# A two-block Flamingo layer on one core: the group loop written out, and the hand-over between two phases rearranged

## The chip, the cores and the metric

One Trainium2 chip, one of its cores. The time is device microseconds of one execution of the whole program. The median of three runs of the kernel before is 1810.36 us (1810.17 to 1814.83). All five engines of the core work side by side, each through its own list of instructions in order; they meet only at semaphores.

## The reference, cut to what matters

The input is x (2 batches, 2048 rows, 512 columns); ctx_1024 gives 77 context rows per batch.

```
x = x + tanh(g_xattn[0]) * attention_0(layernorm(x), ctx)      # one head, softmax over 77 context rows
x = x + tanh(g_ffn[0])   * ternary_ffn(layernorm(x))           # 512 -> 2048, exact GELU, rms norm, 2048 -> 512
x = x + tanh(g_xattn[1]) * attention_1(layernorm(x), ctx)      # 16 heads of 32, Wq, Wkv, Wout
x = x + tanh(g_ffn[1])   * nvfp4_ffn(layernorm(x))             # x and the hidden state are quantised to 4-bit
                                                               # codes with an e4m3 scale per 16 elements
```

The nvfp4 layer is gate and up products (512 -> 2048), silu(gate) * up, the quantisation of that hidden state, and the down product (2048 -> 512). "Codes" below are the quantised values.

## The kernel before, in words

**Groups and stages.** The 4096 rows are worked on in GROUPS = 8 groups of 512 rows, a group being TILES = 4 tiles of 128 rows, all by one hand-ordered software pipeline. A group goes through stage 1 (the first norm and attention, and the norm of the ternary layer), the ternary layer ("up", "down"), stage 3 (the second attention) and stage 4 (the nvfp4 layer). Two phases alternate:

- phase_a(g3, g1) has STEPS = 26 steps n. `attend(g3, n)` does the second attention of group g3: 16 score blocks (4 tiles by 4 chunks of 4 heads), one per step n = 0 to 15. A block is scores on TensorE (into bank 4 or 5), the negated maximum on VectorE (nm3, L913), four exponentials on ScalarE (L534), transposes on TensorE (L1234, banks 6 and 7), a split of the result into two fp16 parts (ScalarE L525, VectorE L918), and the product with the values. Per tile follow the normalised result (on3, L907), its transposes (bank 3, L1242), a split (L542, L928), the output product with w_o (bank 3) and the new state x3 (L935) with its statistics. In the same steps `stage1(g1, n)` does stage 1 of the next group.
- phase_b(g, s4) has SLOTS slots s. It does the ternary layer of group g (up products, two GELUs and a square on ScalarE, a split on GpSimd at L425, DMA transposes, down products), the norm and the queries of group g for its attention, and beside them the whole stage 4 of group s4.

The order is phase_a(None, 0), phase_b(0, None), and then for each g: phase_a(g, g+1), phase_b(g+1, g). The last is phase_a(7, None), with a tail that does stage 4 of group 7. Each of the engines' programs has the six middle rounds inside a hardware loop (`Fori`), and writes out what comes before and after.

**Stage 4 by instructions.** Norm 4 is done for two tiles at a time: statistics, `norm_stats(4, ...)` (L693, L699), the root on GpSimd (`root4`, L406), `x4` (L855), then `quant_x4` in five parts: 0 the block maxima (L825), 1 the block scales (L787 to L805), 2 the scaling (L830), 3 the codes (L834 to L844), 4 codes times scales (L849). The result goes by one DMA transpose (`turn_x`, SyncE) into xqt. 16 units (`gate_up` on TensorE in banks 4 and 5, `tanh4` on ScalarE, `hidden` on VectorE at L867 and L871) fill the hidden state, four units to a tile; `quant4` quantises it in the same five parts, `turn_h` transposes it into hqt, `down4` is 16 products into bank 7, `out4` (L884) adds it to x3, and SyncE stores two tiles at a time.

**What the written order fixes.** START1 holds the steps at which the tiles of stage 1 begin, and VAR2_AT, NORM2_AT, T2_AT and UP_AT (the first three up products) follow from it. VAR4_AT and X4_STEPS place the statistics and the quantisation of the first two tiles' state. In phase_b POST_AT places down4 (one slot later) and out4 (two slots later), QUANT_AT the parts of quant4, and SLOT_NORM1 the first norm of the next group (`norm1`: four statistics L685, a root on GpSimd L401, four L717). An instruction that waits holds everything behind it on its engine.

**GpSimd's order.** In phase_a it does the root for norm 2 (L412) and root4 for tiles 0 and 1; in phase_b it does root4 for tiles 2 and 3 first, then the 16 splits, with the two roots for the rms norm between them, then the roots for norm 3 and for the next norm 1.

Of the kernel before, what the change touches and what calls it, by code (L numbers as in the profile page):

```python
# [27 lines left out]
KF = F // P  # L28
# [16 lines left out]
START1 = (1, 2, 7, 8)  # L45
# [4 lines left out]
VAR4_AT = TILES * NC + 3  # L50
# [11 lines left out]
SLOT_NORM1 = SLOT_Q + 2  # L62
# [5 lines left out]
POST_AT = {TILE_AT[t] + (10 if t < TILES - 1 else 7): t for t in range(TILES)}  # L68
SLOTS = max([SLOT_Q + NC] + [s + 2 for s in POST_AT]) + 1
# [9 lines left out]
DVE_STEPS = 141  # L79
# [4 lines left out]
def build(nc, x, ctx_t, ctx_n, mask, gates, s_in_r, w0, w0_t, b0_c, w_up_t, w_dn_t, wq, bq_c, wkv, bk_c,  # L84
          bv_r, wout, bout_r, gate_w, up_w, down_w, out):
    with ExitStack() as ctx:
# [54 lines left out]
        def f32_at(at, n):  # L141
# [12 lines left out]
              for i in range(2)]  # L154
# [7 lines left out]
               for i in range(2)]  # L162
# [44 lines left out]
                 "wmax_part wmax_all pe_passed dve_passed piece_read piece_codes wt_done sp_passed tanh_done").split()  # L207
# [39 lines left out]
        def _(sp):  # L247
# [58 lines left out]
            def turn_ht(g, t):  # L306
                done = ("ht_even", "ht_odd")[t % 2]
                for i, made in enumerate(("hh", "hl")):
                    want(sp, made, g, CHUNKS * (t + 1))
                    sp.sem_inc(sm["sp_passed"])  # L310
                    if t >= 2 and i == 0:
                        want(sp, "dn", g, t - 1)
                        sp.sem_inc(sm["sp_passed"])
                    sp.dma_start_transpose(ht[i][:, t % 2], hn[i][:, t % 2]).then_inc(sg[done], 16)
# [16 lines left out]
            def turn_x(g, h):  # L331
# [3 lines left out]
                sp.sem_inc(sm["sp_passed"])  # L335
# [3 lines left out]
            def turn_h(g, t):  # L339
# [3 lines left out]
                sp.sem_inc(sm["sp_passed"])  # L343
# [25 lines left out]
            with sp.Fori(0, GROUPS - 2) as g:  # L369
                turns(g, g + 1, g + 2)  # L370
            turns(GROUPS - 2, GROUPS - 1, None)
            turns(GROUPS - 1, None, None)
# [6 lines left out]
        def _(pool):  # L379
# [36 lines left out]
            def phase_b(g, s4, g1):  # L416
                if s4 is not None:
                    root4(s4, 1)
                for s in range(UP_SLOTS):
# [13 lines left out]
                if g1 is not None:  # L433
                    root(1, g1)

            root(1, 0)
# [3 lines left out]
            phase_b(0, None, 1)  # L440
            with pool.Fori(0, GROUPS - 2) as g:
                phase_a(g, g + 1)
                phase_b(g + 1, g, g + 2)
            g = GROUPS - 1
            phase_a(g - 1, g)
            phase_b(g, g - 1, None)
# [7 lines left out]
        def _(act):  # L454
# [111 lines left out]
            with act.Fori(0, GROUPS - 2) as g:  # L566
# [3 lines left out]
            phase_a(g - 1, g)  # L570
            phase_b(g, g - 1)
# [8 lines left out]
        def _(dve):  # L580
            eng = nc.vector
            steps = [0, 0]

            def done(ins):

                steps[1] += 1
                ins.then_inc(sm["dve_step"], 1)

            def settle():
                dve.wait_ge(sm["dve_step"], steps[0] + steps[1])  # L590
# [96 lines left out]
            def norm_stats(stage, g, tiles=range(TILES)):  # L687
# [3 lines left out]
                dve.sem_inc(sm["dve_passed"])  # L691
# [34 lines left out]
            def norm1(g):  # L726
                want(dve, "xin", g)
                for t in range(TILES):
                    tile_stats(1, g, xin, t)
                norm_stats(1, g)  # L730
                norm(1, g, xin)

            def stage1(g, n):

                if (u := tile1_at(n, 1)) is not None:
# [146 lines left out]
            def out4(g, t):  # L882
                want(dve, "dn4", g, t + 1)
                eng.scalar_tensor_tensor(x3[:, t, :], bank[7][:, :], kd[:, :], x3[:, t, :], ALU.mult,  # L884
# [68 lines left out]
            def phase_b(g, s4, g1):  # L953
                if s4 is not None:
                    norm_stats(4, s4, (2, 3))
                for s in range(SLOTS):
# [21 lines left out]
                    if s == SLOT_NORM1 and g1 is not None:  # L978
                        norm1(g1)
# [3 lines left out]
                    else:  # L983
# [9 lines left out]
                        if s - 2 in POST_AT:  # L993
                            out4(s4, POST_AT[s - 2])

# [7 lines left out]
            norm1(0)  # L1003
# [30 lines left out]
            phase_b(0, None, 1)  # L1034
            dve.wait_ge(sm["piece_read"], len(FP4_PIECES))
            dve.wait_ge(sm["wt_done"], WT_DONE)
            pro = steps[1]
            with dve.Fori(0, GROUPS - 2) as g:
                steps[0], steps[1] = g * DVE_STEPS + pro, 0
                phase_a(g, g + 1)  # L1040
                phase_b(g + 1, g, g + 2)
# [290 lines left out]
```

## Time and profile before

| | |
|---|---|
| median of three runs | 1810.36 us |
| profiled execution, its own time | 1809.43 us |
| its span | 1807.6 us |
| VectorE busy | 1422.8 us, 79% |
| TensorE busy | 1353.0 us, 75% |
| ScalarE busy | 692.1 us, 38% |
| GpSimd busy | 240.5 us, 13% |
| mean granted TensorE clock | 0.905 of full |

The span is the part of the execution between the first and the last instruction of the profile; 1.83 us of the execution's time lie around it. The span has a prologue (weights, quantisation of the weights, the first group's stage 1 and ternary layer) up to 288.5 us, seven rounds of phase_a and phase_b of 191 to 197 us each, and from 1653.6 us the last attention and the tail. No engine is busy throughout; which wait ends last changes along a round.

### The profile page before, as it was taken

The page shows a single profiled execution, that of the slowest core. Times are in us where ns is not written, and L with a number is a line of the kernel's source. Part 1 is how long each engine was busy: PE and PEld are TensorE (multiplying, and loading weights), DVE is VectorE, ACT ScalarE, POOL GpSimd, SP SyncE. Part 2 cuts the span into 40 slices and gives each one's busy share as a digit, 9 for nine tenths or more (in the row PEclk, how much of TensorE's full clock was granted, in tenths as well). Part 3 has the DMA queues.
Part 4 walks back from the last instruction along what each step waited for, and adds up shares of the span by engine and source line. Part 5 has one row for each costly group of instructions (what it writes and reads, how often), then busy time and mean ns, then how long its engine had stood idle before and what let it go on. Part 6 is the DMA issues. An engine that isn't in the chain of part 4 may idle for free.

```text
span 1807.6 us, 24307 instructions
## 1 busy us (share of the span) xinstructions
PE 1353.0 (75%) x8120; PEld 699.1 (39%) x8120; DVE 1422.8 (79%) x2437; ACT 692.1 (38%) x2105; POOL 240.5 (13%) x197
## 2 busy tenths in 40 slices
PE   5044747799787978698778978797879886988663
PEld 3021315344453436343533345343634453434321
DVE  6988896878787687778687878768778878786695
ACT  2113206451464227432645146422734164425210
POOL 1002200131003200230013100320013001310000
PEclk9556868899899989999889999999989999999888
DMA  9165761042102320141004210232023200420011
GB/s 350 66 238 156 193 143 36 7 88 63 44 1 61 68 59 14 35 87 53 26 7 88 60 48 1 61 68 59 14 35 73 68 25 7 88 59 24 7 29 47
DMA packets 267433, 120.08 MB, mean 66 GB/s; under 512 B 244090, under 2 KB 244602, under 8 KB 265750
## 3 DMA queue, kind: packets, MB, share of 16 engines
q1 hardware_dynamic: 267286, 118.27, 25.7%
q8 instruction: 75, 1.23, 0.3%
q14 instruction: 72, 0.59, 0.1%
HBM read 49.04 MB, written 8.39 MB: 32 GB/s over the span
## 4 chain that ended last, share of the span: by engine, by line
issue 43%; DVE 26%; PE 21%; DMA 3%; ACT 3%; SPq 2%; POOL 2%; POOLq 0%; DVEq 0%; ACTq 0%
PE bank L1074 15%; PE bank L1163 5%; DVE amax L825 2%; DVE pair L834 2%; DVE th L867 2%; DVE hid L830 2%; SPq L303 1%; ACT region L534 1%; DMA hqt<-pair 1%; DVE pair L842 1%; DVE pair L849 1%; DVE hid L871 1%; DVE pair L844 1%; DVE sc L796 1%; DVE stats L685 1%
## 5 line engine op out<-in xcount | busy, mean ns | idle before, releaser
L1163 PE MATMUL bank<-w_dn,region 128*128 128x512 fp8e4 x1024 | 243.1, 386 | 36.8 <-DMA region<-region 36.8
L1074 PE MATMUL bank<-w_up,xt 128*128 128x512 fp8e4 x1024 | 245.6, 388 | 32.8 <-ACT region L498 17.5
L1074 PE MATMUL bank<-w_gate,xqt 128*128 128x512 bf16 x512 | 147.2, 415 | 127.9 <-DVE th L867 84.1
L507 ACT ACTIVATE th<-bank,half_cg 128x512 f32<-128x512 f32 x128 | 88.0, 687 | 347.4 <-PE bank L1074 347.4
L425 POOL TENSOR_TENSOR region<-g,region 128x512 f16<-128x512 f32 x128 | 177.8, 1394 | 298.9 <-ACT region L498 291.1
L867 DVE SCALAR_TENSOR_TENSOR th<-th,bank 128x512 f32<-128x512 f32 x128 | 87.6, 685 | 133.5 <-ACT th L507 133.5
L534 ACT ACTIVATE region<-bank,nm 128x77 f32<-128x77 f32 x512 | 160.2, 346 | 67.6 <-DVE nm L913 67.6
L1074 PE MATMUL bank<-w_down,hqt 128*128 128x512 bf16 x512 | 132.4, 418 | 56.2 <-DMA hqt<-pair 56.2
L495 ACT ACTIVATE g<-bank 128x512 f32<-128x512 f32 x128 | 76.4, 597 | 245.4 <-PE bank L1074 186.3
L1163 PEld LDWEIGHTS bank<-w_dn,region 128*128 128x128 f16 x1024 | 101.1, 99 | 162.4 <-issue 45.1
L1074 PEld LDWEIGHTS bank<-w_up,xt 128*128 128x128 f16 x1024 | 101.2, 100 | 161.5 <-issue 51.8
L1074 PE MATMUL bank<-w_gup,xqt 128*128 128x512 bf16 x512 | 143.6, 407 | 0.0
L1111 PE MATMUL bank<-ident,region 128*128 128x128 f32 x384 | 61.8, 301 | 100.9 <-DVE region L717 85.0
L1074 PEld LDWEIGHTS bank<-w_gate,xqt 128*128 128x128 bf16 x512 | 48.3, 103 | 207.2 <-DVE th L867 106.6
L472 ACT ACTIVATE xt<-bank 128x512 f16<-128x512 f32 x96 | 55.3, 599 | 179.4 <-PE bank L1111 179.4
L534 ACT ACTIVATION_READ_ACCUMULATOR region<-bank,nm 128x1 f32 x512 | 116.7, 228 | 0.0
L913 DVE TENSOR_REDUCE nm<-bank 128x4 f32<-128x308 f32 x128 | 59.8, 472 | 66.7 <-PE bank L1074 55.0
L1074 PEld LDWEIGHTS bank<-w_down,hqt 128*128 128x128 bf16 x512 | 53.4, 106 | 131.8 <-issue 51.8
L1074 PE MATMUL bank<-w_o,region 128*128 128x512 f16 x384 | 94.8, 400 | 9.2 <-DVE region L928 9.1
L1074 PE MATMUL bank<-keys,region 128*128 128x308 f16 x384 | 75.6, 309 | 32.4 <-ACT region L534 22.5
L1111 PEld LDWEIGHTS bank<-ident,region 128*128 128x128 f32 x384 | 49.5, 155 | 112.9 <-issue 73.3
L525 ACT ACTIVATE region<-bank 77x512 f16<-77x512 f32 x128 | 78.2, 611 | 38.3 <-PE bank L1234 38.3
(206 smaller groups left out, 2469.8 us busy)
## 6 DMA issues: line engine op xcount, KB each, us to landing
xin<-in_x SPq DMA_DIRECT2D x16, 512.0 KB, 4.0
out_x<-x SPq DMA_DIRECT2D x16, 512.0 KB, 3.0
region<-in_w_up_t SPq DMA_DIRECT2D x1, 4096.0 KB, 12.8
hid<-in_gate_w SPq DMA_DIRECT2D x4, 1024.0 KB, 5.3
x<-in_gate_w SPq DMA_DIRECT2D x4, 1024.0 KB, 6.3
hid<-in_up_w SPq DMA_DIRECT2D x4, 1024.0 KB, 5.2
x<-in_up_w SPq DMA_DIRECT2D x4, 1024.0 KB, 5.6
hid<-in_down_w SPq DMA_DIRECT2D x4, 1024.0 KB, 4.8
```

The source lines that it names most:

```text
L425: eng.tensor_tensor(hn[1][:, t % 2, ns], g32[:, s % 2, :], hn[0][:, t % 2, ns], ALU.subtract).then_inc(sg["hl"], 1)
L472: eng.activation(xt[0][:, :, t * P:(t + 1) * P], bank[t % 2][:, :].rearrange("p (k t) -> p k t", k=KD), ACT.Copy).then_inc(sg[f"xh{stage}" ...
L495: eng.activation(g32[:, s % 2, :], bank[s % 2][:, :], ACT.Gelu).then_inc(sg["g32"], 1)
L507: eng.activation(th[:, u % 2, :], bank[4][:, :], ACT.Tanh, scale=half_cg[:, :]).then_inc(sg["th"], 1)
L525: eng.activation(pt3[0][0:M, m % 2], bank[6 + m % 2][0:M, :].rearrange("p (h t) -> p h t", h=HC), ACT.Copy).then_inc(sg["p3h"], 1)
L534: last = eng.activation(p3[:, n % 2, j, :], bank[4 + n % 2][:, j * M:(j + 1) * M], ACT.Exp, bias=nm3[:, n % 2, j:j + 1], accum_out=rs3[:, ...
L825: done(eng.tensor_reduce(peaks, blocks, AX.X, ALU.max, apply_absolute_value=True))
L867: eng.scalar_tensor_tensor(th[:, u % 2, :], th[:, u % 2, :], 1.0, bank[4][:, :], ALU.add, ALU.mult).then_inc(sg["hg"], 1)
L913: eng.tensor_reduce(nm3[:, n % 2, :], bank[4 + n % 2][:, 0:HC * M].rearrange("p (h m) -> p h m", h=HC), AX.X, ALU.max, negate=True).then_i ...
L1074: last = mm(out, lhs, rhs, start=(n == 0), stop=(n == len(pairs) - 1))
L1111: last = tr(bank[t % 2][:, k * P:(k + 1) * P], xn[:, t, k * P:(k + 1) * P], ident[:, :])
L1163: last = mm(bank[2 + t % 2][:, :], ht[i][:, t % 2, f, :], w_dn[:, f, :], start=(f == 0 and i == 0), stop=(f == KF - 1 and i == 1))
```

## The change

- The loop is gone: on every engine the rounds are written out. With it go the increments of four semaphores that nothing waits for (pe_passed, dve_passed, sp_passed), and VectorE's register sum in `settle`.
- The last tile's down4 and out4 leave phase_b. They are at step 2 (TensorE) and step 4 (VectorE) of the following phase_a, and use bank 3 instead of bank 7. The attention's TensorE waits are adapted: step t = 0 waits for one query split at a time (ql, c + 1) instead of all four.
- quant4's last tile: part 3 in slot 28 and part 4 in slot 29, where both were in slot 28. out4 of tile 2 is in slot 31 (was 28). SLOTS is 32 (was 33).
- norm1 of the next group leaves slot 29 of phase_b: its statistics are at steps 0 and 1 of phase_a, the four L717 at step 2. START1 is (3, 4, 9, 10), was (1, 2, 7, 8), so VAR2_AT is 17, NORM2_AT 19, T2_AT 20 and 21, UP_AT 22 to 24 (two later each). Its root on GpSimd moves to the head of phase_a.
- VAR4_AT is 17 (was 19): x4 and the parts of quant_x4 are at steps 19 (x4, 0, 1), 20 (2), 21 (3), 22 (4), where they were at 21 to 24. STEPS stays 26.
- GpSimd's second root4 comes after the first two splits (ROOT4_AFTER = 1).

```diff
-START1 = (1, 2, 7, 8)
+START1 = (3, 4, 9, 10)
+STATS1_AT = {0: (0, 1), 1: (2, 3)}
+NORM1_AT = 2
+LATE_DOWN, LATE_OUT = 2, 4
-VAR4_AT = TILES * NC + 3
+VAR4_AT = TILES * NC + 1
+ROOT4_AFTER = 1
...
-POST_AT = {TILE_AT[t] + (10 if t < TILES - 1 else 7): t for t in range(TILES)}
+QUANT_AT[TILE_AT[-1] + 5], QUANT_AT[TILE_AT[-1] + 6] = (TILES - 1, (3,)), (TILES - 1, (4,))
+DOWN4_AT = {TILE_AT[t] + 11: t for t in range(TILES - 1)}
+OUT4_AT = {TILE_AT[0] + 12: 0, TILE_AT[1] + 12: 1, SLOT_Q + NC: 2}
...
 GpSimd, phase_a:
+                    root(1, g1)
                     want(pool, "var2", g1)
...
 GpSimd, phase_b:
-                if s4 is not None:
-                    root4(s4, 1)
...
                     eng.tensor_tensor(hn[1][:, t % 2, ns], g32[:, s % 2, :], ...)
+                    if s4 is not None and s == ROOT4_AFTER:
+                        root4(s4, 1)
...
 VectorE, stage1:
+                if n in STATS1_AT:
+                    if n == 0:
+                        want(dve, "xin", g)
+                    for t in STATS1_AT[n]:
+                        tile_stats(1, g, xin, t)
+                    if STATS1_AT[n][-1] == TILES - 1:
+                        norm_stats(1, g)
+                if n == NORM1_AT:
+                    norm(1, g, xin)
...
 VectorE, phase_a:
                     attend(g3, n)
+                    if g3 and n == LATE_OUT:
+                        out4(g3 - 1, TILES - 1, 3)
...
 TensorE, attend:
-                    if n == 0:
-                        want(pe, "ql", g)
+                    if t == 0:
+                        want(pe, "ql", g, c + 1)
...
 TensorE, phase_a:
+                    if g3 and n == LATE_DOWN:
+                        down4(g3 - 1, TILES - 1, 3)
...
 each engine:
-            with dve.Fori(0, GROUPS - 2) as g:
+            for g in range(GROUPS - 1):
```

## Rows read from the trace of the kernel before

**Rows 1.** Waits, all engines: engine, line, released by: total us, times, longest.
```profile
DVE nm L913 <- issue: 11.6, 5, 2.6
```

**Rows 2.** VectorE in order of time, two hand-overs: start, us, engine, line [idle before].
```profile
873.22 0.75 DVE L884 SCALAR_TENSOR_TENSOR x<-bank,kd,x 128x512 f32<-128x512 f32 x1 [3.05 <-PE bank L1074]
876.19 0.86 DVE L913 TENSOR_REDUCE nm<-bank 128x4 f32<-128x308 f32 x2 [2.22 <-issue]
878.83 0.48 DVE L913 TENSOR_REDUCE nm<-bank 128x4 f32<-128x308 f32 x1 [1.78 <-PE bank L1074]
...
1652.94 0.75 DVE L884 SCALAR_TENSOR_TENSOR x<-bank,kd,x 128x512 f32<-128x512 f32 x1 [6.44 <-PE bank L1074]
1653.61 0.86 DVE L913 TENSOR_REDUCE nm<-bank 128x4 f32<-128x308 f32 x2
1656.24 0.48 DVE L913 TENSOR_REDUCE nm<-bank 128x4 f32<-128x308 f32 x1 [1.77 <-PE bank L1074]
```

**Rows 3.** TensorE in order of time, the same two hand-overs.
```profile
866.60 6.58 PE L1074 MATMUL bank<-w_down,hqt 128*128 128x512 bf16 x16 [4.86 <-DMA hqt<-pair]
873.02 0.56 PE L1074 MATMUL bank<-keys,region 128*128 128x308 f16 x3
...
1647.81 5.10 PE L1074 MATMUL bank<-w_down,hqt 128*128 128x512 bf16 x16 [4.46 <-DMA hqt<-pair]
1652.74 0.56 PE L1074 MATMUL bank<-keys,region 128*128 128x308 f16 x3
```

**Rows 4.** VectorE ahead of the first hand-over.
```profile
860.32 1.23 DVE L849 TENSOR_TENSOR pair<-pair,sc_b 128x2048 bf16<-128x2048 f16 x1
...
862.13 0.68 DVE L976 TENSOR_TENSOR region<-region 128x512 f16<-128x512 f32 x1
862.73 2.46 DVE L685 BATCH_NORM_STATS2 stats<-xin 128x6 f32<-128x512 f32 x4
...
867.05 1.92 DVE L717 TENSOR_SCALAR region<-xin,mv,rstd 128x512 f32<-128x512 f32 x4 [1.12 <-POOL rstd L401]
```

**Rows 5.** VectorE over the last steps of a phase_a.
```profile
913.38 0.69 DVE L907 TENSOR_TENSOR acc<-bank,rr 128x512 f32<-128x512 f32 x1
...
925.34 0.75 DVE L935 SCALAR_TENSOR_TENSOR x<-bank,tg,xb 128x512 f32<-128x512 f32 x1 [2.35 <-PE bank L1074]
...
927.92 0.99 DVE L855 TENSOR_SCALAR xb<-x,mv,rstd 128x512 f32<-128x512 f32 x2
...
938.38 0.75 DVE L935 SCALAR_TENSOR_TENSOR x<-bank,tg,xb 128x512 f32<-128x512 f32 x1 [2.38 <-PE bank L1074]
...
941.75 2.66 DVE L855 TENSOR_SCALAR xb<-x,mv,rstd 128x512 f32<-128x512 f32 x2 [0.81 <-POOL rstd L406]
```

**Rows 6.** TensorE in the same steps.
```profile
920.89 4.19 PE L1074 MATMUL bank<-w_o,region 128*128 128x512 f16 x12 [0.51 <-DVE region L928]
...
928.15 1.89 PE L1074 MATMUL bank<-w_up,xt 128*128 128x512 fp8e4 x8 [1.98 <-DVE xt L723]
...
935.37 2.75 PE L1074 MATMUL bank<-w_o,region 128*128 128x512 f16 x12
```

**Rows 7.** GpSimd in the same steps.
```profile
913.55 1.64 POOL L412 TENSOR_TENSOR sdev<-ve,powers 128x8 f32<-128x8 f32 x1 [46.54 <-DVE ve L699]
...
941.02 0.69 POOL L406 TENSOR_TENSOR rstd<-ve,powers 128x2 f32<-128x2 f32 x1 [19.05 <-DVE ve L699]
941.69 3.74 POOL L425 TENSOR_TENSOR region<-g,region 128x512 f16<-128x512 f32 x3
```

**Rows 8.** Instructions by line: busy us, mean ns | idle before, released by.
```profile
L495 ACT ACTIVATE g<-bank 128x512 f32<-128x512 f32 x128 | 76.4, 597 | 245.4 <-PE bank L1074 186.3 <-POOL region L425 58.5
```

**Rows 9.** VectorE at the first phase_a of the rounds.
```profile
279.71 2.47 DVE L685 BATCH_NORM_STATS2 stats<-xin 128x6 f32<-128x512 f32 x4 [5.25 <-DMA xin<-in_x]
...
291.61 0.48 DVE L913 TENSOR_REDUCE nm<-bank 128x4 f32<-128x308 f32 x1 [1.64 <-PE bank L1074]
```

**Rows 10.** VectorE at the end of the last attention.
```profile
1711.02 0.69 DVE L867 SCALAR_TENSOR_TENSOR th<-th,bank 128x512 f32<-128x512 f32 x1 [3.71 <-ACT th L507]
```

More of the change, by code:

```diff
@@ L367, in turns @@
                 store(g, 1)
[L369 to L372, printed above, removed]
+            for g in range(GROUPS):
+                turns(g, g + 1 if g + 1 < GROUPS else None, g + 2 if g + 2 < GROUPS else None)
             want(sp, "stored", GROUPS - 1)
@@ L439, in _ @@
             eng.partition_all_reduce(red[:, 2:5], wmax[:, :], P, RMAX).then_inc(sm["wsum_all"], 1)
-            phase_b(0, None, 1)
-            with pool.Fori(0, GROUPS - 2) as g:
+            phase_b(0, None)
+            for g in range(GROUPS - 1):
                 phase_a(g, g + 1)
-                phase_b(g + 1, g, g + 2)
+                phase_b(g + 1, g)
             g = GROUPS - 1
-            phase_a(g - 1, g)
-            phase_b(g, g - 1, None)
             phase_a(g, None)
@@ L565, in _ @@
             phase_b(0, None)
-            with act.Fori(0, GROUPS - 2) as g:
+            for g in range(GROUPS - 1):
                 phase_a(g, g + 1)
@@ L880, in quant4, with out4 @@
                 quantise(buf[:, :], h_sc[:, :], h_g[:, :], parts, sg["hq"])
-            def out4(g, t):
+            def out4(g, t, b=7):
                 want(dve, "dn4", g, t + 1)
-                eng.scalar_tensor_tensor(x3[:, t, :], bank[7][:, :], kd[:, :], x3[:, t, :], ALU.mult,
+                eng.scalar_tensor_tensor(x3[:, t, :], bank[b][:, :], kd[:, :], x3[:, t, :], ALU.mult,
                                          ALU.add).then_inc(sg["out4"], 1)
@@ L1033, in _ @@
             scalar(kd[:, :], inv[:, 2:3], tg[:, 3:4], ALU.mult)
-            phase_b(0, None, 1)
+            phase_b(0, None)
             dve.wait_ge(sm["piece_read"], len(FP4_PIECES))
             dve.wait_ge(sm["wt_done"], WT_DONE)
-            pro = steps[1]
-            with dve.Fori(0, GROUPS - 2) as g:
-                steps[0], steps[1] = g * DVE_STEPS + pro, 0
+            for g in range(GROUPS - 1):
                 phase_a(g, g + 1)
-                phase_b(g + 1, g, g + 2)
-                assert steps[1] == DVE_STEPS, steps[1]
-            steps[0], steps[1] = (GROUPS - 2) * DVE_STEPS + pro, 0
+                phase_b(g + 1, g)
             g = GROUPS - 1
-            phase_a(g - 1, g)
-            phase_b(g, g - 1, None)
             phase_a(g, None)
@@ L1179, in gate_up, with down4 @@
                     last.then_inc(sg["gate" if i == 0 else "gu"], 1)
-            def down4(g, t):
-                want(pe, *(("out4", g, t) if t else ("p3l", g)))
+            def down4(g, t, b=7):
+                if b == 7:
+                    want(pe, *(("out4", g, t) if t else ("p3l", g)))
+                else:
+                    want(pe, "qh", g + 1)
                 want(pe, "hqt", g, 16 * (t + 1))
-                product(bank[7][:, :], [(hqt[:, k, :], w_down[:, k, :]) for k in range(KF)]).then_inc(sg["dn4"], 1)
+                product(bank[b][:, :], [(hqt[:, k, :], w_down[:, k, :]) for k in range(KF)]).then_inc(sg["dn4"], 1)
             def query(g, c):
@@ L1232, in attend @@
                         want(pe, "p3l", g, m - 1)
+                    elif m == 1 and g:
+                        want(pe, "out4", g - 1, TILES - 1)
                     for j in range(HC):
@@ L1240, in attend @@
                         want(pe, "x3", g, t)
+                    elif g:
+                        want(pe, "out4", g - 1)
                     for k in range(KD):
@@ L1282, in _ @@
             pe.wait_ge(sm["wt_done"], WT_DONE)
-            with pe.Fori(0, GROUPS - 2) as g:
+            for g in range(GROUPS - 1):
                 phase_a(g, g + 1)
```

49 lines of the change are left out of this document (13 added, 36 removed).

## Prediction

> **What bounds the kernel now.** I read the waits of all engines first, then VectorE in order of time over one hand-over from phase_b to phase_a, TensorE and GpSimd beside it, and last the end of a phase_a. The page's shares (VectorE 79%, TensorE 75%) name no single bound. In a phase_a VectorE is busy except for a few waits; in phase_b TensorE and VectorE take turns. The time that nobody uses lies at two places, and the change touches both.
>
> The first is the hand-over. The codes of the last tile are finished at 860.32 + 1.23 = 861.55 [rows 4]. TensorE then idles 4.86 us for their transpose, multiplies from 866.60 to 873.02, and only then begins the attention's scores [rows 3]. VectorE meanwhile does the next group's norm 1 (862.73 to 869), waits 3.05 us for that product, and then 2.22 us more for nothing but its own instructions ("issue") [rows 2]. There are five such issue waits, 11.6 us in all [rows 1], one for each of the five turns back of the loop. Where the rounds are already written out (1652.94) the first reduce follows out4 without one [rows 2].
>
> The second is the end of phase_a: VectorE waits 2.35 and 2.38 us for the output products (x3 of tiles 2 and 3) and 0.81 us for GpSimd's root [rows 5]. The output product's transposes and the product itself stand behind up products in TensorE's list [rows 6].
>
> **The hand-over, part by part.** I measure from the start of the late down product to step 2's reduce (nm3 of block 2), since both before and after nothing of the attention can run past it.
> - Before, in a looped round: 866.60 to 878.83 = 12.2 us. Written out: 1647.81 to 1656.24 = 8.4 us [rows 2, 3].
> - After: the codes come one query split later, because part 4 now stands behind it: 0.6 us (862.13 to 862.73) [rows 4]. The transpose is unchanged. Scores of blocks 0 and 1 go in ahead of the product. Then the product D, then block 2's scores and its reduce, 0.75 (the three products take 0.56, a fourth follows) [rows 3].
> - D took 6.4 us at 866.60 and 4.9 at 1647.81 [rows 3]; at the rate of 12 products in 2.75 [rows 6] it would be 3.5. I take 5.0: TensorE still idles some 4 us ahead of it, as in both measured cases.
> - Looped: 12.2 - 0.6 - 5.0 - 0.75 = **5.9 us gained** (4.5 to 7.4). Written out: 8.4 - 0.6 - 4.9 - 0.75 = **2.15**.
>
> What does VectorE do meanwhile? Two query splits, out4 of tile 2, two reduces, four statistics and the aggregates: 1.2 + 0.7 + 0.9 + 2.5 + 0.8 = 6 us, against the 10 us of transpose and product. So the statistics of norm 1 are hidden there, and so are the loop's 2.3 us: **the straight line and the late product are not two gains that add up**; 11.6 of the 29.5 us that five looped hand-overs give come from either. Not hidden are the four L717 at step 2 (1.92, [rows 4]) and out4 at step 4 (0.75, [rows 2]). They stand ahead of reduces that ScalarE's exponentials wait for, but VectorE has idle time between its reduces here (1.78 at step 2 before [rows 2]). I charge 0.5 us (0 to 2.6). If the product's wait ever became shorter than 6 us, the statistics would cost up to 4.
>
> Moved along at no cost: SyncE's store of tiles 2 and 3 waits for out4 at step 4, and the next user of that buffer is x3 at step 9. ScalarE's load of its table for the exponentials lies in TensorE's wait. out4 of tile 2, three slots later, frees bank 7, which nobody needs before step 3.
>
> **The end of phase_a.** Before, VectorE goes from on3 at 913.38 to x4 of tiles 2 and 3 at 941.75: 28.4 us [rows 5], of which 5.5 are the three waits and 22.8 work. After:
> - The same work, and 1.4 us that come from earlier steps, since norm 2 is two steps later (a statistics and the aggregates). It is only moved, so the comparison is with 28.4 + 1.4 = 29.8.
> - x4 of tiles 0 and 1 now stands at step 19, two steps behind norm 2's variance, while GpSimd does L412 (1.64) and then root4 (0.7) [rows 7]; VectorE has 1.6 us to do in between. Wait: 0.85.
> - The waits of 2.35 and 2.38 go: x3 of tile 2 is covered by x4 and the scales. But nothing is left for step 23. VectorE's last split for the up products is followed on TensorE by an up product, 1.7 (1.89 less overlap), and the output product, 2.95 (2.75 for twelve, one more follows) [rows 6]. Wait: 4.7.
> - root4 for tiles 2 and 3 now waits for two splits. The second of them needs the second up product (1.7 behind the output product), the two GELUs (0.6 each, [rows 8]), and 1.2 on GpSimd (3.74 for three), then the root, 0.7 [rows 7]: x4 starts 4.9 us behind the output product. Without this edit it would be 2.1 + 0.8. Its price is about 2.1 us, a wait of 2.8 where 0.81 stood.
> - Against it stands what x4 itself takes: 2.66 for two, beside GpSimd's 3.74 us of three splits begun 0.06 us earlier, where the pair for tiles 0 and 1 takes 0.99 [rows 5, 7]. With two of the splits already done I take 1.1 back.
>
> Sum: 22.8 + 1.4 - 1.1 + 0.85 + 4.7 + 2.8 = 31.5 against 29.8: **1.7 us lost**. The output product took 4.19 in one place and 2.75 in the other [rows 6]; TensorE has little to do ahead of it after the change, so I add 0.8. Lost: 2.5 (-0.5 to 8).
>
> The skill has a rule on the shared port: the Trainium skill, "SBUF — State Buffer", section "Who interferes with whom", says that an exclusive lock lets one of VectorE's two-port operations or GpSimd run at a time, and the later one blocks until the other has finished. The 2.66 for two L855 fits it [rows 5]. By the rule alone the moved splits would give back all of 1.67 us where I take 1.1; it speaks for the edit, yet it says nothing of what the root then waits for.
>
> That ScalarE waited 58.5 us for the first split [rows 8] I count as nothing: the phase_b behind it starts with VectorE's hidden units, which follow x4 and its parts.
>
> **The rest.** The first attention: norm 1 with its wait for x leaves the way (279.71, after 5.25 us idle) [rows 9]. Step 2's reduce was at 291.61; with blocks 0 and 1 right behind the last query it comes at about 284: 7.6 gained, 3.0 given back (0.5 + 2.5). The last attention has no stage 1 beside it: 2.15 gained, and the first L867 of the tail, which waited 3.71 us for gates that waited for x's codes [rows 10], finds them done, since the codes are finished two steps earlier. Prologue: the first block maxima lie beside norm 1's root, 0.7.
>
> Looped rounds: 5 x (-5.9 + 0.5 + 2.5) = -14.5. The sixth, written out: -2.15 + 3.0 = +0.85. First: -4.6. Last: -2.15 - 3.7 = -5.85. Prologue: -0.7. Together **-24.8 us**. The profiled execution took 1809.43 (span 1807.6 and 1.83 around it), 0.93 below the median, so: 1810.36 - 24.8 = 1785.5, rounded to **1785**.
>
> **Rivals.**
> - *The tail of phase_a costs nothing.* For it: waits of 2.35, 2.38 and 0.81 vanish, and GpSimd is out of VectorE's way. Against: nothing fills step 23. Then six rounds keep 2.5 us more: 1785 - 15 = 1770. Chance 0.22.
> - *Phase_a is VectorE's, so what is moved in is paid in full.* 2.6 instead of 0.5 in six rounds: +13, and D at 6.4, +1.4 in five: 1785 + 13 + 7 = 1805, just past 0.3%. For it: VectorE has few idle stretches after step 5. Against: idle time at steps 2 to 4. Chance 0.09 for a time within 0.3%, counted with lesser mixtures.
> - *Slower: the end of phase_a falls to the 1.2 GHz level.* TensorE has almost nothing to do in steps 20 and 21. If the up product, the output product and the next up product all ran at the lower level, they would cost some 1.7 + 2.0 + 1.7 more, and the split and root behind them too: 5.4 more than the 4.7 and 2.8 above. With the 0.8 already in it, the tail loses 1.7 + 5.4 = 7.1 a round, 4.6 more than forecast, in six rounds 28: 1813. It decides from 24.8 / 6 = 4.1 us a round on. For it: 4.19 at 920.89 [rows 6]. Against: 2.75 at 935.37, behind two up products at the full rate. Chance 0.03.
> - *The straight line does not remove the issue waits* (instructions are fetched as slowly in a row). Against: the written-out hand-over has none [rows 2]. Even so they would lie in the product's wait: less than 2 us in all. It changes nothing.
>
> My forecast keeps 0.66. A measurement of this kernel tells about 0.3%, 5.4 us, from no change. Faster by more: 0.92; within: 0.05; slower: 0.03. The range that holds 8 in 10 takes in the first rival nearly whole and half of the second: 1768 to 1800.
>
> **What would show it.** Right: step 2's reduce 10 to 12 us behind the late codes in every round; no reduce waiting for "issue"; L717 of norm 1 right after that reduce; a wait of L935 of tile 3 near 4.7 us and of the last L855 pair near 2.8 where 2.38 and 0.81 stood; the tail's first L867 without 3.71. Wrong: a late product above 7 us, waits of ScalarE's exponentials at steps 3 to 6 that were not there, or output products above 4 us in each round.

## The result, and the profile after

The changed kernel takes 1832.78 us (median of 7 runs, 1830.8 to 1835.2) against 1811.41 for the one before (7 runs beside it): ratio 1.0106, 95% interval 1.0087 to 1.0124. It is **slower** by 1.1%, where 1785 and faster was forecast. The profiled execution took 1830.9 (span 1828.7, mean granted clock 0.874 against 0.905).

The hand-over did what was forecast. VectorE, one round (start, us, engine, line, [idle before]):

```profile
875.96 0.47 DVE L906 TENSOR_REDUCE nm<-bank 128x4 f32<-128x308 f32 x1
...
877.91 1.27 DVE L677 BATCH_NORM_STATS2 stats<-xin 128x6 f32<-128x512 f32 x2
...
883.58 0.48 DVE L906 TENSOR_REDUCE nm<-bank 128x4 f32<-128x308 f32 x1 [3.77 <-PE bank L1060]
```

and TensorE beside it:

```profile
878.11 4.91 PE L1060 MATMUL bank<-w_down,hqt 128*128 128x512 bf16 x16 [3.71 <-DMA hqt<-pair]
882.86 0.56 PE L1060 MATMUL bank<-keys,region 128*128 128x308 f16 x3
```

From the start of the late product to step 2's reduce: 883.58 - 878.11 = 5.47 us, where it was 12.2 [rows 2, 3]; the forecast was 5.75, with 5.0 from the product's start to the next one's, and that is 4.75 here (882.86 - 878.11). Norm 1's statistics lie ahead of the wait, hidden, and no reduce waits for "issue" any more.

Most of the time went at the end of phase_a. VectorE from on3 of tile 2, to be laid beside [rows 5]:

```profile
918.97 0.67 DVE L900 TENSOR_TENSOR acc<-bank,rr 128x512 f32<-128x512 f32 x1
...
926.27 1.00 DVE L848 TENSOR_SCALAR xb<-x,mv,rstd 128x512 f32<-128x512 f32 x2 [0.94 <-POOL rstd L404]
...
931.70 1.92 DVE L708 TENSOR_SCALAR region<-xin,mv,rn 128x512 f32<-128x512 f32 x4
...
938.42 1.28 DVE L714 TENSOR_TENSOR xt<-bank,xt 128x512 f16<-128x512 f32 x2
...
948.83 0.75 DVE L928 SCALAR_TENSOR_TENSOR x<-bank,tg,xb 128x512 f32<-128x512 f32 x1 [6.27 <-PE bank L1060]
...
953.56 1.82 DVE L848 TENSOR_SCALAR xb<-x,mv,rstd 128x512 f32<-128x512 f32 x2 [2.77 <-POOL rstd L404]
...
956.97 1.13 DVE L783 TENSOR_SCALAR ex<-sc 128x64 f32<-128x64 f32 x1
```

TensorE in the same steps and at the start of phase_b, beside [rows 6]:

```profile
925.39 4.31 PE L1060 MATMUL bank<-w_o,region 128*128 128x512 f16 x12 [0.42 <-DVE region L921]
...
939.25 1.94 PE L1097 MATMUL bank<-ident,region 128*128 128x128 f32 x8 [3.15 <-DVE xt L714]
942.61 3.37 PE L1060 MATMUL bank<-w_up,xt 128*128 128x512 fp8e4 x8 [1.42 <-DVE xt L714]
945.82 2.75 PE L1060 MATMUL bank<-w_o,region 128*128 128x512 f16 x12
...
952.08 1.03 PE L1060 MATMUL bank<-w_gate,xqt 128*128 128x512 bf16 x4
...
963.59 1.89 PE L1060 MATMUL bank<-w_gate,xqt 128*128 128x512 bf16 x4 [7.90 <-DVE th L860]
...
966.98 3.15 PE L1060 MATMUL bank<-w_up,xt 128*128 128x512 fp8e4 x8
```

The same two units of gates in the kernel before:

```profile
943.78 1.89 PE L1074 MATMUL bank<-w_gate,xqt 128*128 128x512 bf16 x4 [5.44 <-DMA xqt<-pair]
...
952.62 1.04 PE L1074 MATMUL bank<-w_gate,xqt 128*128 128x512 bf16 x4 [3.29 <-DVE th L867]
```

And the two stretches of the changed kernel as windows (window, its length; busy time of PE, PEld, DVE, ACT, POOL; granted clock; DMA share, GB/s):

```profile
919.00:953.60 34.60, 23.60 (x138) 12.81 (x139) 23.46 (x58) 10.65 (x20) 5.34 (x6) 0.75 0.04 8
953.60:972.50 18.90, 11.00 (x38) 4.24 (x37) 12.18 (x22) 5.61 (x13) 3.36 (x3) 0.73 0.40 67
```

Read: the first up product begins 23.6 us behind on3 of tile 2, where it began 14.8 us behind it (928.15 - 913.38) [rows 5, 6]; it takes 3.37 instead of 1.89; tile 3's output product, whose own input was there by 940.3, stands behind it. The granted clock is 0.75, so for about half of this stretch TensorE ran at 1.2 GHz (the other level is 2.4). At the start of phase_b the lower level has changed places. Before, the first unit's four gate products took 1.89 and the second unit's 1.04; now the first take 1.03 and the second 1.89, in all the rounds that have a phase_b behind them, and the second unit is the one that VectorE waits for.

Cut at five events, one round of every version reads as follows (us; D is the start of the tile-3 down product). The cuts come from rows like those above: step 2's reduce, on3 of tile 2, x4 of tiles 2 and 3, the third hidden unit behind it, the next D. One round of each version is shown; rounds of one version differ by up to 3.6 us in one column.

```
                              D->step 2  ->on3(2)  ->x4(2,3)  ->3rd unit  ->next D   round
before                           12.23     34.55     28.37      16.83      105.82   197.80
after                             5.47     35.39     34.59      18.91      105.42   199.78
straight line alone               9.26     34.25     26.87      15.90      104.92   191.20
 + stage 1 two steps later        8.51     35.26     32.74      19.01      105.38   200.90
 + late product (norm 1 in b)     6.43     33.91     26.71      16.73      107.36   191.14
   + root behind two splits       5.39     33.92     28.41      15.06      106.94   189.72
   + codes at step 19             6.40     33.90     32.44      18.15      107.37   198.26
   + both                         6.59     33.93     32.28      17.46      107.75   198.01
after, root first                 5.71     35.39     32.75      18.42      105.70   197.97
after, codes at step 21           5.68     35.39     33.38      17.91      105.65   198.01
after, both old                   5.75     35.39     32.05      18.99      105.77   197.95
```

The five looped rounds of before last 194.6 to 197.8 (mean 196.1); the one shown is the longest, a little above the 191 to 197 given for the rounds above. Means are safer than single rounds. Over these five rounds, before and after, the five columns are 11.8 and 5.6, 34.4 and 35.4, 27.5 and 34.8, 16.8 and 18.4, 105.6 and 105.7; the round is 196.1 and 199.9.

### The profile page after: what moved, and what is told of

It is laid out like the page before. It is cut to its first block, busy times and chain, and to the rows that moved or that the text cites. A ratio compares the mean times of both kernels' runs of the same rounds, so it can differ in the third digit from the quotient of the medians.

```text
span 1828.7 us, 22472 instructions
## 1 busy us (share of the span) xinstructions
PE 1380.1 (75%) x8120; PEld 710.9 (39%) x8120; DVE 1415.7 (77%) x2437; ACT 694.9 (38%) x2105; POOL 240.6 (13%) x197
## 4 chain that ended last, share of the span: by engine, by line
DVE 42%; PE 38%; issue 6%; ACT 6%; DMA 4%; SPq 2%; POOL 2%; DVEq 0%; POOLq 0%; ACTq 0%
PE bank L1060 28%; PE bank L1147 6%; DVE amax L818 4%; DVE hid L823 3%; DVE pair L827 3%; ACT region L528 3%; DVE th L860 2%; DMA hqt<-pair 2%; DVE stats L677 2%; PE bank L1223 2%; PE bank L1097 2%; DVE sr L793 2%; DVE region L708 2%; DVE pair L835 2%; DVE hid L864 1%
## 5 line engine op out<-in xcount | busy, mean ns | idle before, releaser
L1060 PE MATMUL bank<-w_up,xt 128*128 128x512 fp8e4 x1024 | 257.7, 403 | 15.9 <-DVE xt L714 11.3
L1097 PE MATMUL bank<-ident,region 128*128 128x128 f32 x384 | 70.1, 330 | 137.4 <-DVE region L708 98.9
L1097 PEld LDWEIGHTS bank<-ident,region 128*128 128x128 f32 x384 | 55.1, 171 | 154.2 <-issue 100.8
L1060 PE MATMUL bank<-w_o,region 128*128 128x512 f16 x384 | 102.2, 422 | 6.6 <-DVE region L921 6.6
L1060 PE MATMUL bank<-xt,w_q 128*128 128x512 f16 x384 | 87.1, 385 | 1.4 <-DVE xt L714 1.4
```

Of the source, the lines that this page charges most:

```text
L1060: last = mm(out, lhs, rhs, start=(n == 0), stop=(n == len(pairs) - 1))
L1097: last = tr(bank[t % 2][:, k * P:(k + 1) * P], xn[:, t, k * P:(k + 1) * P], ident[:, :])
```

## The experiments

All are the kernel before or after with the edit shown; each was timed beside the kernel before (4 to 10 runs each). A ratio is that of the times to the kernel before, with its 95% interval in brackets.

**The straight line alone.** Kernel before.

```
-            with dve.Fori(0, GROUPS - 2) as g:      (and so on every engine)
+            for g in range(GROUPS - 2):
```

> The kernel before with its loop written out on every engine and nothing else changed. What I forecast for this part: the five issue waits of VectorE's reduce (11.6 us in all) go, because the written-out hand-over has none. Expected 1799 to 1800. Rival: a long program is fetched more slowly than a loop, and the straight line itself is what makes the changed kernel slow; then 1811 or more.

Measured 1793.98, ratio 0.9908 [0.9887, 0.9929]. That is 5 us below the expectation. The issue waits are gone, and the hand-over shown is 3.0 us shorter. Over the five rounds the mean goes from 196.1 to 192.0 us: 2.9 in the hand-over (11.8 to 8.9), 0.7 at the end of phase_a (in the round shown the granted clock there is 0.98, before 0.92), 0.5 in the last column, and nothing at the start of phase_b (16.8 and 16.9; the 15.90 in the table is the shortest of its rounds).

**The changed kernel with GpSimd's root first, with the codes at step 21, and with both.**

```
-VAR4_AT = TILES * NC + 1
+VAR4_AT = TILES * NC + 3
...
+                if s4 is not None:          (head of GpSimd's phase_b)
+                    root4(s4, 1)
-                    if s4 is not None and s == ROOT4_AFTER:
-                        root4(s4, 1)
```

> The changed kernel with GpSimd's second root ahead of the splits again. Theory: the root behind two splits holds x4 of tiles 2 and 3 for 2 us a round (wait 2.77 instead of 0.81), and TensorE then idles for 7.9 us ahead of the second gate product and falls to the lower clock level, 2 us more. So 2 to 4 us less in each of seven rounds: 1833 - 14 to 28 = 1805 to 1819. Rival: the root ahead brings back GpSimd's lock on x4 (2.66 for the pair instead of 1.82), so the edit is neutral: 1828 to 1833.

> The changed kernel with the state's statistics and code pieces back at steps 19 and 21 to 24. Theory: x4, the block maxima and the scales (4.6 us of VectorE) at step 19 stand ahead of norm 2, so everything that TensorE waits for comes later, it has almost nothing to do for 20 us and runs at 0.75 of its clock. With them behind norm 2 the wait of 6.3 us for x3 of tile 3 is filled again: 4 to 5 us less a round, 1833 - 30 = 1803 (1798 to 1812). Rival: the two steps by which stage 1 is later do the harm, whatever the codes do: 1825 to 1833.

> Both at once: the codes at their old steps and the root ahead of the splits. What is left of the change is the straight line, the late down product and norm 1 in phase_a. If both edits of the phase's end do the harm, and the hand-over gains 6 us a round as measured: 1785 to 1795. Rival (norm 1 in phase_a with stage 1 two steps later costs what the hand-over gives): 1808 or more.

Measured, in this order, 1824.53 (ratio 1.007 [1.0053, 1.0088]), 1820.44 (1.0051 [1.0033, 1.007]) and 1820.83 (1.005 [1.0034, 1.0066]). The first two lie between their theories and their rivals, the third is what its rival said. Together these two edits cost 12 us. The codes undone give back all 12, whether the root is undone as well or not; the root undone alone gives 8. With both undone the kernel is still 27 us above the straight line alone, and that is what was left to explain.

**Stage 1 two steps later, alone.** The straight line, norm 1 left in phase_b, no late product:

```
-START1 = (1, 2, 7, 8)
+START1 = (3, 4, 9, 10)
```

> The kernel before, its loop written out, and START1 = (3, 4, 9, 10) alone: stage 1, norm 2 and the up products two steps later, norm 1 left in phase_b, no late product. Theory (the delay alone starves TensorE at the end of phase_a): 5 us more from on3 of tile 2 to the codes, 3 more up to the third hidden unit, in six rounds 48 less what the middle gives: 1794 + 25 to 48 = 1819 to 1842. Rival (norm 1's work inside phase_a or the late product costs, not the delay): 1794 to 1800.

Measured 1836.18, ratio 1.0135 [1.0117, 1.0153]: **42 us over the straight line for this one line**, within the theory's range. VectorE in this version (its lines are those of before):

```profile
925.92 0.67 DVE L907 TENSOR_TENSOR acc<-bank,rr 128x512 f32<-128x512 f32 x1
...
938.63 0.99 DVE L855 TENSOR_SCALAR xb<-x,mv,rstd 128x512 f32<-128x512 f32 x2
939.65 1.22 DVE L825 TENSOR_REDUCE amax<-xb 128x64 f32<-128x1024 f32 x1
...
943.24 1.28 DVE L723 TENSOR_TENSOR xt<-bank,xt 128x512 f16<-128x512 f32 x2
...
955.28 0.75 DVE L935 SCALAR_TENSOR_TENSOR x<-bank,tg,xb 128x512 f32<-128x512 f32 x1 [6.31 <-PE bank L1074]
```

x4 of tiles 0 and 1 with its scales (938.63 to 943.24, 4.6 us) now stands ahead of norm 2's splits (L723). TensorE's transposes of tiles 2 and 3 wait 5.31 us for the first split. Not all of the delay is the codes: the first pair of splits begins 17.3 us behind on3 of tile 2, where it began 7.6 behind it in the straight line alone, and norm 2's results themselves come 3.1 us later behind on3 (7.1 for 4.0), by the two steps. This version doesn't tell the two apart. The run that would, stage 1 late and the codes moved behind the splits, was not made.

**Norm 1 back in phase_b.** The changed kernel with its straight line and its late product; stage 1 from step 1 again, codes at 21, root first.

```
-START1 = (3, 4, 9, 10)
+START1 = (1, 2, 7, 8)
...
+                    if s == SLOT_NORM1 and g + 1 < GROUPS:      (SLOT_NORM1 = SLOT_Q + 3)
+                        norm1(g + 1)
```

> The changed kernel with its straight line and its late down product, but norm 1 back in phase_b (one statement, at slot SLOT_Q + 3), stage 1 from step 1 again (norm 2 at step 17), the codes at step 21 and the root ahead of the splits. Theory (stage 1 two steps later is what costs, the late product gives 3.5 us a round beyond the straight line): the straight line's 1794 less 6 x 3.5, with up to 0.6 a round back for norm 1's statistics standing elsewhere: 1773 to 1778, the stretch from step 2's reduce of tile 2 to the codes of tiles 2 and 3 near 27 us. Rival (the late product itself disturbs phase_a, by its place in TensorE's list or the bank it takes): 1794 or more, with that stretch above 30 us.

Measured 1778.02, ratio 0.9817 [0.98, 0.9834]: the theory's number. Here norm 2's splits (L713) come first and the codes (L845) after them:

```profile
897.42 0.69 DVE L897 TENSOR_TENSOR acc<-bank,rr 128x512 f32<-128x512 f32 x1
...
905.05 1.28 DVE L713 TENSOR_TENSOR xt<-bank,xt 128x512 f16<-128x512 f32 x2
...
909.26 1.27 DVE L713 TENSOR_TENSOR xt<-bank,xt 128x512 f16<-128x512 f32 x2
910.45 0.99 DVE L845 TENSOR_SCALAR xb<-x,mv,rstd 128x512 f32<-128x512 f32 x2
...
924.13 2.66 DVE L845 TENSOR_SCALAR xb<-x,mv,rstd 128x512 f32<-128x512 f32 x2 [0.81 <-POOL rstd L403]
```

**On that version, root and codes again.** The root behind two splits alone, the codes at step 19 alone, both (edits as above, the other way round).

> The version with norm 1 back in phase_b (1778), with GpSimd's second root behind two splits as in the changed kernel, codes at step 21. Theory (with stage 1 early the second split is long there; the root costs only what stands before it, and the codes at step 19 are what cost 42 us in the version with both): 1778 to 1788. Rival (the root behind the splits starves phase_b here too): 1795 to 1820.

> The version with norm 1 back in phase_b (1778), codes at step 19 instead of 21, root ahead of the splits. Theory (the nine small instructions of the codes stand ahead of the splits for the up products, TensorE waits 3.7 us for these and falls to the lower level): 1805 to 1820. Rival (the root is what costs): 1778 to 1790.

> As the run with norm 1 back in phase_b, but with the changed kernel's codes at step 19 and its root behind two splits. Theory (in the changed kernel these two cost 12 us together because the up splits come late; with norm 2 at step 17 they stand between it and its transposes): 4 to 12 us above that run. Rival (they cost only where stage 1 is late): within 2 us of it, or below.

Measured, in this order: root behind **1769.49** (0.9755 [0.9733, 0.9778]), codes early 1825.95 (1.0075 [1.0053, 1.0096]), both 1820.44 (1.0048 [1.0032, 1.0064]). The codes two steps earlier cost 48 us, 6 more than that theory's upper end; the root, for which a small price was expected, gains 8.5; the version with both was expected within 12 us of 1778 and lies 42 above it, so both its theory and its rival failed. The codes version, VectorE:

```profile
918.47 0.69 DVE L897 TENSOR_TENSOR acc<-bank,rr 128x512 f32<-128x512 f32 x1
...
926.14 1.00 DVE L845 TENSOR_SCALAR xb<-x,mv,rstd 128x512 f32<-128x512 f32 x2
...
930.75 1.28 DVE L713 TENSOR_TENSOR xt<-bank,xt 128x512 f16<-128x512 f32 x2
...
935.20 1.28 DVE L713 TENSOR_TENSOR xt<-bank,xt 128x512 f16<-128x512 f32 x2
...
948.14 0.75 DVE L925 SCALAR_TENSOR_TENSOR x<-bank,tg,xb 128x512 f32<-128x512 f32 x1 [5.87 <-PE bank L1060]
```

Again the codes stand ahead of the splits, whose second pair begins 16.7 us behind on3 where it began 11.8 behind it (935.20 - 918.47 against 909.26 - 897.42). That is 4.9 of the 5.7 us by which this stretch grew (26.71 to 32.44), and here nothing but the codes has moved. The codes thus stand ahead of the splits in both versions, and the two cost about the same (42 and 48 us). TensorE in the codes version:

```profile
926.28 4.80 PE L1060 MATMUL bank<-w_o,region 128*128 128x512 f16 x12 [0.38 <-DVE region L918]
...
936.54 2.92 PE L1060 MATMUL bank<-w_up,xt 128*128 128x512 fp8e4 x8 [3.73 <-DVE xt L713]
```

The output product takes 4.80 us where it took 2.76, and it begins with the codes, not behind them; the transposes just ahead of it (923.43) took 1.83 for 1.11. TensorE was at the lower level before this round's codes ran, and what brought it there was not found.

The root's gain stands in VectorE's codes of tiles 2 and 3. With the root behind two splits:

```profile
922.74 1.82 DVE L845 TENSOR_SCALAR xb<-x,mv,rstd 128x512 f32<-128x512 f32 x2 [0.81 <-POOL rstd L403]
...
931.09 0.68 DVE L857 SCALAR_TENSOR_TENSOR th<-th,bank 128x512 f32<-128x512 f32 x1
```

8.35 us from x4 to the first hidden unit, where it was 10.03 (924.13 to 934.16): GpSimd has done two of its three splits before x4 begins, and the root still comes 0.81 after the variance.

**Norm 2 ahead of the codes at step 19.** The changed kernel.

```
+                    if g1 is not None and n == NORM2_AT:
+                        stage1(g1, n)
                     attend(g3, n)
```

> The changed kernel with stage 1 ahead of the attention's part at step 19 alone, so that norm 2's results (1.92 us) stand ahead of the codes of tiles 0 and 1 (4.6 us) on VectorE. Theory (what comes late to TensorE costs; of the 6.2 us that the end of phase_a lost, up to 4 are these codes ahead of norm 2): 1800 to 1818. Rival (the last waits of phase_a are for the output product and the root, whichever comes first): 1828 to 1836.

Measured 1831.97, ratio 1.0108 [1.0087, 1.013]: the rival's number, and the theory failed.

```profile
926.40 1.92 DVE L708 TENSOR_SCALAR region<-xin,mv,rn 128x512 f32<-128x512 f32 x4
928.23 1.00 DVE L848 TENSOR_SCALAR xb<-x,mv,rstd 128x512 f32<-128x512 f32 x2
...
937.75 1.28 DVE L714 TENSOR_TENSOR xt<-bank,xt 128x512 f16<-128x512 f32 x2
```

Norm 2's results come 5.3 us earlier (926.40 for 931.70), TensorE transposes at 929.80 instead of 932.30, and the splits come at 937.75 for 938.42: they stand in a later step, behind the codes all the same. Norm 2's results alone, 5.3 us earlier, bring nothing; that the splits are what counts fits this, but no run moved them alone.

**The up products behind the output product.** The changed kernel, up products at steps 23 to 25.

```
-UP_AT = {NORM2_AT + 3: 0, NORM2_AT + 4: 1, NORM2_AT + 5: 2}
+UP_AT = {NORM2_AT + 4: 0, NORM2_AT + 5: 1, NORM2_AT + 6: 2}
```

> The changed kernel with the three up products of phase_a one step later (steps 23 to 25 instead of 22 to 24; one step more in phase_a). TensorE's list then has tile 3's output product ahead of the first up product, whose inputs are late. Theory (the output product is ready at 940.3 and starts at 945.8 only because the transposes and the first up product stand ahead of it): x3 of tile 3 some 3 to 4.5 us earlier, the root and the codes then wait for splits that come later, 1 to 3 us a round gained: 1813 to 1827. Rival (the up products' own way to the gelu, the split and the root is the bound): 1833 to 1845.

Measured 1820.07, ratio 1.0034 [1.0018, 1.005].

```profile
940.33 0.75 DVE L928 SCALAR_TENSOR_TENSOR x<-bank,tg,xb 128x512 f32<-128x512 f32 x1 [2.60 <-PE bank L1060]
...
946.79 1.83 DVE L848 TENSOR_SCALAR xb<-x,mv,rstd 128x512 f32<-128x512 f32 x2 [4.50 <-POOL rstd L404]
```

The wait for tile 3's product falls from 6.27 to 2.60, the wait for the root behind splits grows from 2.77 to 4.50: 2.1 us a round are the place in TensorE's list.

**TensorE kept busy.** The changed kernel with 8, 12 and 4 products that nobody reads, at steps 20, 21 and 22; and the 1778 version with 20 of them at the last step of phase_a. The kernel's own work is all there.

```
+                    if g3 and g1 is not None and n in EXTRA:
+                        want(pe, "p3", g3, TILES * NC)
+                        for i in range(EXTRA[n]):
+                            mm(bank[5][:, :], hqt[:, i % KF, :], w_down[:, i % KF, :], ...)
```

> The changed kernel with products that nobody reads (8, 12 and 4 of 128x512, at steps 20, 21 and 22) in TensorE's idle time of the end of phase_a. Theory (the lower clock level is a part of the price): granted clock of the stretch from 0.75 to above 0.9, up and output products at 1.9 and 2.8 instead of 3.4 and 4.3, 2 to 4 us less a round: 1809 to 1821. Rival (only the lateness costs, the products' rate is covered by waits for VectorE): 1831 or more, since the added products can only delay others.

> The version with norm 1 back in phase_b (1778) and twenty products of 128x512 that nobody reads at the last step of phase_a, where TensorE waits 5.4 us for the transposed codes. Theory (phase_b's first gates there run at the lower level, 1.89 instead of 1.03): 0.5 to 1.5 us a round less: 1769 to 1775. Rival (VectorE's codes are the bound at this place, the gates' rate is covered): 1777 to 1780.

The first measured 1825.47 (1.0075 [1.0057, 1.0093]), 7.3 us below the changed kernel: clock 0.95 for 0.75 in this stretch, first up product 1.90 for 3.37, the stretch 32.66 for 34.59. So filling the gap brings some 1.2 us a round net, less than expected; what the level alone costs may be more, since the added products take time too. The second measured 1799.37 (0.9934 [0.991, 0.9959]), 21 us **worse**, outside both the theory's and the rival's range:

```profile
933.07 1.04 PE L1061 MATMUL bank<-w_gate,xqt 128*128 128x512 bf16 x4 [1.07 <-DMA xqt<-pair]
...
941.87 1.89 PE L1061 MATMUL bank<-w_gate,xqt 128*128 128x512 bf16 x4 [5.17 <-DVE th L858]
...
945.25 3.12 PE L1061 MATMUL bank<-w_up,xt 128*128 128x512 fp8e4 x8
```

The gates at 933.07, which nobody waits for, got the higher level (1.04); the ones at 941.87, which VectorE waits for, now run at the lower one (1.89; 1.04 without the extra products). The stretch from x4 to the third unit went from 16.73 to 19.62, and the one ahead of it took 28.4 in five of six rounds where it took 26.7. The changed kernel has the same pattern at the start of phase_b, first gates 1.03 and second 1.89, without any added products.

**The root behind two splits on the straight line.** Kernel before, loop written out, `root4(s4, 1)` moved behind s == 1.

> The kernel before with its loop written out (1794) and GpSimd's second root behind two splits, nothing else of the change. Theory (the two splits are ready before x3 of tile 3 there, so the root waits for nothing, and VectorE's codes run without GpSimd beside them: 1.67 us a round): 1782 to 1787. Rival (it gains only together with the late product): 1792 to 1796.

Measured 1795.01, ratio 0.9902 [0.9867, 0.9937]: no gain over the straight line's 1793.98, the rival's number. The codes of tiles 2 and 3 are shorter here as well (15.06 from x4 to the third unit in every round), but in every other round the end of phase_a took 31.2 instead of 26.9 us. Same instructions, two rounds (windows as above, from on3 of tile 2):

```profile
708.20:735.10 26.90, 21.12 (x132) 11.01 (x130) 20.48 (x44) 10.79 (x23) 4.82 (x4) 0.81 0.00 1
...
903.20:930.10 26.90, 17.65 (x135) 9.78 (x132) 23.66 (x51) 10.77 (x23) 6.44 (x6) 0.99 0.00 1
```

Tile 2's output product took 5.30 us in the first and 2.76 in the second. The whole round took 195.4 and 190.4.

**More work in each round.** In six of these versions three or four of the six middle rounds lasted 197.8 to 198.1 us, which looked as if the clock's level gave back what an edit saves. Two versions got the block maxima of the last tile's hidden values twice (2.29 us on VectorE):

```
+                if t == TILES - 1 and 0 in parts:
+                    done(eng.tensor_reduce(amax[:, :], buf.rearrange(...), AX.X, ALU.max, ...))
```

> The version with the up products one step later (1820, its rounds repeat after 197.98 us) and the block maxima of the last tile's hidden values made twice: 2.29 us more of VectorE's work ahead of the hand-over in each round. Theory (waits add up): 7 x 2.3 = 16 more, 1834 to 1838, rounds of 200.3. Rival (the clock's level takes or gives back what a round is longer or shorter): rounds of 198.0 again, 1820 to 1826.

> The version with norm 1 back in phase_b (1778, rounds of 191.14 us) with the same second reduction. Theory (waits add up): 7 x 2.3 = 16 more, 1792 to 1796, rounds of 193.4. Rival (the clock's level decides): rounds that fall to 198 us, 1815 to 1825, or stay at 191.1, 1778 to 1783.

Measured 1845.73 (1.0176 [1.0151, 1.02]), 25.7 more, and 1799.42 (0.9929 [0.9907, 0.995]), 21.4 more: both above the theory's range. The expectations counted the added reduction seven times; there are eight groups, and it runs once in each, the last one in the tail: 8 x 2.29 = 18.3 us. So 7.4 and 3.1 us come on top. A middle round takes 201.2 instead of 198.0 us in the first (means over six), 193.1 instead of 190.8 in the second. The rival falls: neither version's rounds stay at their period, and the second's don't go to 198. In the second the rounds grow by just what was added, and the rest lies outside them (first late product at 481.2 for 474.9; from the seventh to that of the tail 150.0 for 146.4). In the first the rounds grow by 3.2, 0.9 more than was added, and why was not found.

## Why the prediction was wrong

- **The hand-over**, forecast at 5.75 us: 5.47. Right, with its terms; the statistics of norm 1 are hidden. Of the 6.8 us gained in the round shown, the straight line alone brings 3.0 (9.26 left). Over the whole kernel it brings 18 us where 11.6 were expected of it.
- **The middle of phase_a.** Forecast +0.5, less the 1.4 that move out of it: 33.65. Measured 35.39. The version with stage 1 late and norm 1 in phase_b has 35.26, so nearly all of it is the late stage 1 (35.26 - 34.25 = 1.0 against the straight line) and not norm 1: the 1.4 us that moved out brought nothing back. Which waits took their place was not traced.
- **The end of phase_a: the step that failed.** "It is only moved, so the comparison is with 28.4 + 1.4 = 29.8." The working did charge the late splits: its terms make 22.8 + 1.4 + 0.85 + 4.7 + 2.8 + 0.8 = 33.35 for the stretch, 5.0 more than 28.4, and 34.59 came in the round shown. Two of the waits came as forecast (0.94 for 0.85, 2.77 for 2.8); the one for tile 3's output product was 6.27 for 4.7, and 1.5 of the difference is the up product at 3.37. What was wrong is what should have come back elsewhere to pay for it: the 1.4 out of the middle and 1.1 at x4. By means over five rounds the forecast was -5.9, -0.9, +5.0, -1.1 and 0 for the five columns, 2.9 us less a round; measured were -6.1, +1.0, +7.3, +1.6 and +0.1, 3.8 more. So the miss of 6.7 us a round is 1.9 in the middle, 2.3 at the end of phase_a and 2.7 at the start of phase_b. Of the 2.3, 0.9 is the base: the round measured is of the kind with 28.4, and three of the five looped rounds have 26.95.
- **Two edits, one price.** Norm 2 moved two steps later and the codes two steps earlier. Either alone puts 4.6 us of codes ahead of norm 2's splits, and costs 42 or 48 us. Both of them cost no more than one (1824.53 with the root first, where stage 1 late without the early codes has 1820.83 and the early codes without late stage 1 have 1825.95), which is why undoing the codes alone gave so little. The forecast took the two as one bundle and never priced them apart. That the order is what costs is shown for the codes, since nothing else moved in that version; for the late stage 1 it is argued from the rows, since its results come later by themselves too.
- **Phase_b's start at less than no cost.** Forecast -1.1 for x4. x4 fell from 2.66 to 1.82, and although a later split meets the scales (L783: 1.13 where the same operation on tiles 0 and 1 takes 0.20), 0.84 was left at the first hidden unit (9.29 us behind x4, from 953.56 to 962.85, where it was 10.13, from 941.75 to 951.88). But the second unit's gates and the up product behind them then ran at the lower level (1.89, 3.15), 6.4 us from 963.59 to 969.97 where the same three took 3.5 (952.62 to 956.08), and 16.83 became 18.91. Nothing in the forecast put TensorE's level beyond phase_a.
- **The root and the shared port.** The Trainium skill, "SBUF — State Buffer", section "Who interferes with whom", says that GpSimd and a two-port operation of VectorE lock each other out, the later one blocking until the other has finished. The forecast took up to 1.67 us from the rows for it (2.66 - 0.99). The trace agrees in the version with early splits, where the root's place gives 1.68 (10.03 to 8.35). In the changed kernel the splits come too late to be out of the way, and 0.84 is left.
- **First and last round.** The last (from its late product to the end of the span) took 152.1 for 159.8, 7.7 less, forecast 5.85 less. The first late product came at 478.7 for 476.0, 2.7 later where some 5 earlier was forecast: it holds one end of phase_a too.
- **The rivals.** The slower one (1.2 GHz at the end of phase_a, 1813, chance 0.03) had the sign, but filling the gap with products gave back only 7 of the 48 us between forecast and result, and its condition was not what came in the round shown: tile 3's output product ran at the full rate (2.75), the first up product and the second unit's gates did not. The rival that charges the moved work in full had the middle of phase_a, at a smaller size. That either edit of the order alone costs some 7 us a round was in no rival.

The whole by medians, each step on top of the one before: straight line -18; stage 1 late +42; late product with norm 1 in phase_a -15; codes early with the root behind +12. The order matters: on a version with stage 1 early, the early codes alone cost 48. The version with straight line, late product and root behind splits, and without the other two, takes 1769.49 and beats both kernels, 42 us below before.

## What to carry to other kernels

When two pieces of work move in an in-order list, write down for each what it now stands ahead of, and follow that one to the engine that idles for it: here 4.6 us of work with time to spare overtook splits that TensorE needed, and cost 8 us a round. Charge what is moved in, and count on what is moved out only where a wait shows that it comes free: here 1.4 us were taken as "only moved", and the stretch that they left grew by 1.0. Try each edit of a bundle alone and on the version without the bad one: the root behind the splits costs 8 us in one order, gains 8.5 in another, and does nothing on the straight line alone.

## What the runs showed of the hardware

- Identical instructions ran at the one or the other level of TensorE's clock in alternate rounds of one execution (output product 2.76 or 5.30), and the round was 5 us longer at the lower one (195.4 for 190.4). One round is not a sample.
- Filling TensorE's idle time raised the granted clock in one place (0.75 to 0.95, 7 us gained) and in another the lower level fell on products that are on the path (gates 1.89 for 1.04, 21 us lost). What decides which products get it was not found.
- 2.29 us of added work on VectorE cost 3.2 us a round in one version (198.0 to 201.2) and 2.3 in the other (190.8 to 193.1), means over six rounds.
